# A sparse-attention layer with experts: how block 1's Q, the first key's count, block 0's exact Q and unit 0's first norm are made

**Profile.** How to read it: one execution, slowest core, us unless ns; L and a number is a source line. 1 busy time by engine, 2 the same in 40 slices (tenths; PEclk the granted TensorE clock), 3 DMA queues, 4 the chain that set the end, 5 groups by cost and what they waited for, 6 DMA issues and landing times.

```text
span 138.9 us, 4895 instructions; the slowest of 8 cores (132.4 to 138.9 us)
## 1 busy us (share of the span) xinstructions
PE 120.5 (87%) x2031; PEld 91.5 (66%) x2031; DVE 97.1 (70%) x258; ACT 59.6 (43%) x133; POOL 59.2 (43%) x80
## 2 busy tenths in 40 slices
PE   5779978079999999999989979998997999999920
PEld 1654645056676777677668857787986887978820
DVE  6778467215987997799883993698589318975571
ACT  2323564014456446556481643518493403264100
POOL 8936895701411435324700000056633704497331
PEclk9975799757999999999999999999999999999995
DMA  4780044163222022212000000894000099502002
GB/s 78 183 240 0 8 84 88 30 135 74 61 56 51 20 60 64 61 57 61 7 5 0 5 9 18 133 288 171 5 0 0 5 143 276 190 2 76 0 0 76
DMA packets 13017, 9.79 MB, mean 70 GB/s; under 512 B 6450, under 2 KB 10932, under 8 KB 12996
## 3 DMA queue, kind: packets, MB, share of 16 engines
q1 hardware_dynamic: 12848, 9.28, 27.2%
q10 hardware_dynamic: 148, 0.20, 1.0%
HBM read 7.77 MB, written 0.56 MB: 60 GB/s over the span
## 4 chain that ended last, share of the span: by engine, by line
PE 51%; DVE 15%; DMA 9%; SPq 7%; issue 5%; POOL 5%; ACT 3%; POOLq 1%; DVEq 0%; ACTq 0%
PE bank_b L564 16%; PE bank_o L564 12%; PE bank_kv L564 11%; PE bank_a L564 7%; DMA gate_b<-gate_dram 4%; SPq L404 4%; SPq L410 3%; POOL hid L505 3%; DMA wq_in_sb<-in_wq_t 2%; DMA qbd_bf<-q_bf 2%; PE bank_kv L619 2%; DVE wq_sb L1024 2%; POOL rstd L498 1%; DVE gated_g L1207 1%; DVE gated_u L1210 1%
## 5 line engine op out<-in xcount | busy, mean ns | idle before, releaser
L505 POOL TENSOR_TENSOR hid<-probs,gated_u 128x512 f32<-128x512 f32 x15 | 19.4, 1302 | 38.3 <-ACT probs L962 36.6
L1076 DVE TENSOR_REDUCE rowmax<-bank_a 128x4 bf16<-128x512 f32 x32 | 20.5, 683 | 8.6 <-PE bank_a L564 8.3
L908 ACT ACTIVATE probs<-bank_b 128x512 f32<-128x512 f32 x32 | 17.4, 595 | 13.7 <-PE bank_b L564 13.7
L962 ACT ACTIVATE probs<-gated_g 128x512 f32<-128x512 f32 x16 | 10.1, 628 | 22.0 <-DVE gated_g L1207 21.9
L466 POOL TENSOR_SCALAR perm<-table_later,wins 128x64 f32<-128x64 f32 x12 | 5.4, 447 | 29.0 <-DVE beats L1069 29.0
L564 PE MATMUL bank_b<-qbd_hl,kt_hi 32*128 32x256 f32 x128 | 16.3, 333 | 0.0
L564 PEld LDWEIGHTS bank_kv<-w_sb,hid 128*128 128x128 f32 x108 | 14.3, 191 | 2.1 <-POOL hid L505 0.9
L564 PE MATMUL bank_kv<-w_sb,hid 128*128 128x128 f32 x108 | 15.3, 278 | 0.3 <-POOL hid L505 0.3
L564 PE MATMUL bank_b<-table_first,mask 32*128 32x256 bf16 x56 | 8.1, 285 | 5.6 <-DMA qbd_bf<-q_bf 5.0
L564 PE MATMUL bank_a<-q_hl,w_hi 128*128 128x512 f32 x36 | 12.0, 414 | 0.2 <-DVE gated_u L1210 0.2
L564 PE MATMUL bank_b<-q_hl,w_hi 128*128 128x512 f32 x36 | 12.0, 414 | 0.0
(11 more groups left out here) (155 smaller groups left out, 298.0 us busy)
## 6 DMA issues: line engine op xcount, KB each, us to landing
gate_b<-gate_dram SPq DMA_DIRECT2D x16, 256.0 KB, 7.2
gate_b<-in_w SPq DMA_DIRECT2D x6, 192.0 KB, 2.9
qbd_hl<-q_hl SPq DMA_DIRECT2D x8, 112.0 KB, 2.6
w_sb<-in_w SPq DMA_DIRECT2D x3, 192.0 KB, 2.4
xn_sb<-in_x SPq DMA_DIRECT2D x2, 256.0 KB, 5.7
out_y<-xn_sb SPq DMA_DIRECT2D x4, 128.0 KB, 1.9
xt_sb<-in_x_t SPq DMA_DIRECT2D x2, 192.0 KB, 5.2
table_later<-in_consts SPq DMA_DIRECT2D x1, 224.0 KB, 5.0
```

The lines of the kernel that those rows point to most:

```text
L505: pool.tensor_tensor(hid[:, n % 2, :], silu_g[:, n % 2], gated_u[:, n % 2], ALU.mult).then_inc(routed_ready, 1)
L908: act.activation(probs[:, i % 2, PER_BANK * g:PER_BANK * (g + 1)].rearrange("p h q -> p (h q)"), bank_b[g][:], ACT.Exp, scale=SCALE).then_ ...
L962: act.activation(silu_g[:, n % 2], branch, ACT.Silu).then_inc(silu_done, 1)
L1076: dve.tensor_reduce(rowmax[:, i % 2, g], bank_a[g][:].rearrange("p (a j) -> p a j", a=PAIRS), AX_X, ALU.max).then_inc(max_ready, 1)
```

**Timings so far.**

- median of 3 runs: 141.88 us (140.54 to 142.07)
- profiled execution, its own time: 140.77 us
- span of its slowest core, core 6: 138.9 us (cores 132.4 to 138.9)
- mean granted clock, core 6 and core 1: 0.937 and 0.975
- busy on core 6: PE, DVE, ACT, POOL: 120.5, 97.1, 59.6, 59.2 us
- chain that ended last, by engine: PE 51%, DVE 15%, DMA 9%, SPq 7%

**Reference program.**

```python
# x: (16, 512, 128); 16 heads of 8; each query keeps 64 keys
key_scores = x @ Wks + bks
masked = where(causal, key_scores[:, None, :], -inf)
_, top_k_idx = top_k(masked, 64)
top_k_idx = minimum(top_k_idx, pos[None, :, None])   # early queries repeat keys
logits = einsum('bhtd,bhtkd->bhtk', q, k[gathered]) / sqrt(8)
out = einsum('bhtk,bhtkd->bhtd', softmax(logits), v[gathered])
x = layernorm(x + out @ Wo.T + bo)
scores = softmax(x @ gate_w.T)                       # 8 experts, the best 2 of them
y = shared_expert(x) + sum of chosen experts: (silu(xe @ w1) * (xe @ w3)) @ w2
x = layernorm(x + y)
```

**Patch.**

- Rough Q of block 1 is no longer copied by the queue but multiplied out by GpSimd (`spread_next_bf`); the queue's rough copies start at block 2, and each sequence's exact copies are issued before its rough ones.
- The exact Q has the head outside the block, so that each partition's blocks 1 to 7 are one run of 3,584 bytes.
- The count of block 0's repeated key was a multiplication of the probabilities by GpSimd (`weigh`); now its logarithm is added to the logits by three products for each group of heads, for the three bfloat16 parts of the logarithm.
- Unit 0's first norm moves from ScalarE to GpSimd.
- The first table is smaller, goes by SyncE's queue, and VectorE widens the identity from bfloat16.

```diff
@@ -62,9 +62,10 @@
 WIDE, NARROW = 1, WORD
-FIRST_PARTS = [("ident", P, WIDE), ("before", P, WIDE), ("head", SLOTS, WIDE), ("minus_same", P, NARROW), ("mask0", P, NARROW)]
-LATER_PARTS = [("seen", P, NARROW), ("future", P, NARROW), ("ident_bf", P, NARROW), ("negid", P, NARROW),
-               ("slot", KEEP, WIDE), ("times", QB, WIDE), ("tie_at", EXPERTS * EXPERTS, WIDE)]
+LOG_PARTS = 3
+FIRST_PARTS = [("head", SLOTS, WIDE), ("ident_bf", P, NARROW), ("before", P, NARROW), ("minus_same", P, NARROW), ("mask0", P, NARROW)]
+LATER_PARTS = [("seen", P, NARROW), ("future", P, NARROW), ("slot", KEEP, WIDE), ("negid", P, NARROW)]
+LATER_PARTS += [(f"log_times{n}", P, NARROW) for n in range(LOG_PARTS)] + [("tie_at", EXPERTS * EXPERTS, WIDE)]
 CONST_PARTS = FIRST_PARTS + LATER_PARTS
@@ -76,7 +77,6 @@
     t = {
-        "ident": (r == c),
         "before": (r < c),
@@ -90,11 +90,15 @@
-        "times": np.where(np.arange(QB)[None, :] == r, KEEP - np.arange(QB)[None, :], 1),
-
         "tie_at": np.broadcast_to(-1e-37 * np.tril(np.ones((EXPERTS, EXPERTS)), -1).reshape(1, -1), (P, EXPERTS ** 2)),
...
     }
+
+    left = np.where(c == u, -np.log(KEEP - u) / SCALE, 0.0)
+    for n in range(LOG_PARTS):
+        part = (left.astype(np.float32).view(np.uint32) & np.uint32(0xffff0000)).view(np.float32)
+        t[f"log_times{n}"] = part
+        left = left - part
@@ -125,7 +129,8 @@
                 at += w // per
-        ident = tables["ident"]
+        ident_sb = sb("ident_sb", [P, P])
+        ident = ident_sb[:]
         ident_bf, negid_bf = tables["ident_bf"], tables["negid"]
@@ -157,7 +162,7 @@
-        qbd_hl = sb("qbd_hl", [P, SEQS, NBLK, 2, SLOTS, QB], F32R)
+        qbd_hl = sb("qbd_hl", [P, SEQS, SLOTS, NBLK, 2, QB], F32R)
         qbd_bf = sb("qbd_bf", [P, SEQS, NBLK, SLOTS, QB], BF16)
...
@@ -390,6 +396,7 @@
             sp.dma_start(wq_in_sb[:], wq_t).then_inc(wq_in, 16)
+            sp.dma_start(table_first[:], consts[:, 0:N_FIRST]).then_inc(first_in, 16)
             sp.dma_start(xt_sb[:, 1, tokens(0)], x_t[1][:, tokens(0)]).then_inc(xt_in[1][0], 16)
@@ -399,17 +406,17 @@
             for s in range(SEQS):
-                sp.wait_ge(q_ready, nth_q(s, 1))
-                for h in range(SLOTS):
-                    sp.dma_start(qbd_bf[slot_rows(h), s, FIRST:NBLK, h, :],
-                                 q_bf[slot_rows(h), s, FIRST * QB:T].rearrange("p (k q) -> p k q", q=QB)
-                                 ).then_inc(spread_bf_in[s], 16)
                 sp.wait_ge(q_lo_done, nth_q(s, 1))
...
                 for h in range(SLOTS):
-                    sp.dma_start(qbd_hl[slot_rows(h), s, FIRST:NBLK, :, h, :].rearrange("p k v q -> p (k v) q").bitcast(F32),
-                                 q_hl[slot_rows(h), s, FIRST:NBLK].rearrange("p k v q -> p (k v) q").bitcast(F32)
+                    sp.dma_start(qbd_hl[slot_rows(h), s, h, FIRST:NBLK].rearrange("p k v q -> p (k v q)").bitcast(F32),
+                                 q_hl[slot_rows(h), s, FIRST:NBLK].rearrange("p k v q -> p (k v q)").bitcast(F32)
                                  ).then_inc(spread_hl_in[s], 16)
+                sp.wait_ge(q_ready, nth_q(s, 1))
+                for h in range(SLOTS):
+                    sp.dma_start(qbd_bf[slot_rows(h), s, FIRST_BF:NBLK, h, :],
+                                 q_bf[slot_rows(h), s, FIRST_BF * QB:T].rearrange("p (k q) -> p k q", q=QB)
+                                 ).then_inc(spread_bf_in[s], 16)
             sp.dma_start(wo_sb[:], wo_t).then_inc(wo_in, 16)
@@ -447,7 +454,7 @@
             pool.memset(too_many[:], -(KEEP - 0.5) * BIG).then_inc(half_set, 1)
-            pool.memset(qbd_hl[:, 0, FIRST:NBLK].bitcast(F32), 0.0).then_inc(hl_zeroed, 1)
+            pool.memset(qbd_hl[:, 0, :, FIRST:NBLK].rearrange("p h k v q -> p h (k v q)").bitcast(F32), 0.0).then_inc(hl_zeroed, 1)
             pool.wait_ge(wkvs_in, 16)
@@ -456,7 +463,7 @@
                 pool.tensor_tensor(
-                    qbd_hl[:, s, 0, v], q_hl[:, s, 0, v].unsqueeze(1).to_broadcast(shape),
+                    qbd_hl[:, s, :, 0, v], q_hl[:, s, 0, v].unsqueeze(1).to_broadcast(shape),
                     tables["head"].unsqueeze(2).to_broadcast(shape), ALU.mult).then_inc(qlo_ready if v else qhi_ready, 1)
@@ -475,24 +482,17 @@
-            def weigh(i):
-
-                pool.wait_ge(exp_done, HALVES * i + 2)
-                e = probs[0:QB, i % 2]
-                pool.tensor_tensor(e, e, tables["times"][0:QB, :].unsqueeze(1).to_broadcast([QB, HEADS, QB]),
-                                   ALU.mult).then_inc(weighted, 1)
-
             def shift_of(u, sets, negated, ready, done):
-                pool.wait_ge(negated, u + 1)
+                pool.wait_ge(negated, 1)
                 pool.wait_ge(ready, u + 1)
...
                 pool.wait_ge(moments_ready, per_unit * (u + 1))
-                if sets == 0:
-                    wait(pool, x1_ready, u)
+                if (u, sets) == (1, 0):
+                    pool.wait_ge(x1_ready[0], 1)
                 pool.tensor_tensor(var[:, sets], mv[:, sets, :, 1], eps[:], ALU.add).then_inc(added, 1)
@@ -503,6 +503,14 @@
                 pool.tensor_tensor(hid[:, n % 2, :], silu_g[:, n % 2], gated_u[:, n % 2], ALU.mult).then_inc(routed_ready, 1)
+
+            def spread_next_bf(s):
+
+                shape = [P, SLOTS, QB]
+                pool.wait_ge(q_ready, nth_q(s, 0))
+                pool.tensor_tensor(
+                    qbd_bf[:, s, 1], q_bf[:, s, QB:2 * QB].unsqueeze(1).to_broadcast(shape),
+                    tables["head"].unsqueeze(2).to_broadcast(shape), ALU.mult).then_inc(next_bf_ready, 1)
@@ -523,16 +531,20 @@
                     begin(1)
+                    spread_next_bf(0)
                 if i == 1:
                     spread_values(1, 1)
-                    pool.memset(qbd_hl[:, 1, FIRST:NBLK].bitcast(F32), 0.0).then_inc(hl_zeroed, 1)
+                    spread_next_bf(1)
+                    pool.memset(qbd_hl[:, 1, :, FIRST:NBLK].rearrange("p h k v q -> p h (k v q)").bitcast(F32), 0.0).then_inc(hl_zeroed, 1)
                 if 1 <= i and turn_of(i - 1)[1] + 2 <= NCAND:
                     spread_values(turn_of(i - 1)[0], turn_of(i - 1)[1] + 2)
-                if i in (1, 2):
-                    weigh(i - 1)
                 if i == 12:
                     inverse_deviation(0, 0, mv_ready, UT, var_done, rstd_ready)
-                    shift_of(0, 0, negated, rstd_ready, shift_ready)
+                    pool.wait_ge(rstd_ready, 1)
+                    for t in range(UT):
+                        last = pool.tensor_scalar(x1[:, 0, t, :], z1[:, 0, t, :], mv[:, 0, t, 0:1], rstd[:, 0, t:t + 1],
+                                                  ALU.subtract, ALU.mult)
+                    last.then_inc(x1_ready[0], 1)
                 if i in (3, 4):
@@ -633,6 +645,8 @@
                     pe.wait_ge(qbf_ready, s + 1)
+                elif k < FIRST_BF:
+                    pe.wait_ge(next_bf_ready, s + 1)
                 else:
@@ -671,11 +685,17 @@
                     own = slice(GROUP * (g % 2), GROUP * (g % 2 + 1))
+                    if k == 0:
+                        for part in range(LOG_PARTS):
+                            mm(bank_b[half][:].rearrange("p (h q) -> p h q", q=QB)[:, :, own], tables[f"log_times{part}"][rows, :],
+                               minus_same_bf[rows, own].unsqueeze(1).to_broadcast([GROUP, PER_BANK, GROUP]),
+                               start=first and part == 0, stop=False)
+                        first = False
                     return mm(bank_b[half][:].rearrange("p (h q) -> p h q", q=QB)[:, :, own], mask_of(s, k)[rows, :],
...
                 return mm(bank_b[half][:, SLOTS * QB * (g % 2):SLOTS * QB * (g % 2 + 1)], k_[rows, s, cand_of(k) % KRING, :],
-                          qbd_hl[rows, s, k, v].rearrange("p h q -> p (h q)"), start=False, stop=False)
+                          qbd_hl[rows, s, :, k, v], start=False, stop=False)
@@ -721,8 +741,6 @@
                 pe.wait_ge(exp_done, HALVES * i + 2)
-                if k == 0:
-                    pe.wait_ge(weighted, s + 1)
                 for col in range(2):
@@ -742,7 +760,7 @@
             def turn_x1(u):
-                pe.wait_ge(x1_ready, u + 1)
+                pe.wait_ge(x1_ready[u], 1)
                 if u == 0:
@@ -808,6 +826,7 @@
             pe.wait_ge(first_in, 16)
+            pe.wait_ge(ident_ready, 1)
             turn(0, 1)
@@ -864,7 +883,6 @@
             act.dma_start(bias_rows[0:1, KVS:KVS + C], bq.rearrange("c o -> o c")).then_inc(bias_in, 16)
-            act.dma_start(table_first[:], consts[:, 0:N_FIRST]).then_inc(first_in, 16)
@@ -909,12 +927,12 @@
             def norm1(u):
-                act.wait_ge(shift_ready, u + 1)
+                act.wait_ge(shift_ready, 1)
                 act.wait_ge(rstd_ready, u + 1)
...
                                           scale=rstd[:, 0, t:t + 1])
-                last.then_inc(x1_ready, 1)
```

(23 more changed lines are left out.)

**Forecast.** The first turns were taken as bound by the queue that spreads Q, not TensorE. A gain between core 6's 5 to 6 us and core 1's some 3 gave 141.9 minus 4.5, 137.4 us, range 135.3 to 139.8.

**Outcome.** Change in run time: -3.0%.

The change took the median from 141.21 us to 136.50 us (135.95 to 136.97): ratio 0.970, 95% interval 0.966 to 0.974. The profiled execution took 136.55 us; its slowest core, core 3, has a span of 134.7 us, and the cores lie between 131.5 and 134.7 us, where they lay between 132.4 and 138.9 before. The forecast was 137.4 us, range 135.3 to 139.8. In 14 more executions of the kernel before, the slowest core spanned 137.9 to 141.0 us; in the four after, 134.1 to 135.2.

A forecast was written before the change was run, and what follows sets the result against it.

The forecast's parts named there:

- The copies' landing: Queue spreading Q, core 6: first sequence's exact copy there near 23 us, the second's, eight issues later, near 28.5.
- The extra products: TensorE's block 0 turns: twelve added products of 256 columns each; 24 cost at most 2.5 us, about 1.5 net.
- The first norm on GpSimd: Four operations of about 0.7 us each, from 68.12 to near 71, ahead of the transposition at 72.24: neutral.
- The identity's copy: VectorE's copy of the identity, added by the change, costs about 0.2 us.
- The early core: Core 1, whose wait for the rough copies was shorter: TensorE begins the turn some 3 us earlier.
- between the two cores' gains: Slowest core's gain, set between core 6's 5 to 6 us and core 1's some 3: 141.9 minus 4.5 us.
- The way to a slower result: 192 exact products read scattered runs 0.03 us slower each: 5.8 us against 4.5 gained, 143.2 us; chance of slower 0.06.

**Why the prediction was right, and which steps missed.**

The time lay 0.9 us below the forecast of 137.4 us, well inside the range of 135.3 to 139.8.

**The main cause.** TensorE had waited, on every core, 3.2 to 5.8 us for copies that spread the rough Q; after the change the longest wait there is 1.0 us. Two things were done together for it: GpSimd makes the rough Q of block 1, and the queue issues the exact copies ahead of the rough ones. With the first alone the kernel took 139.82 us against 141.57 us before (ratio 0.990), because TensorE then waited for the exact copies, on the slowest core until 32.14 us, where turn 4 began (turns are counted from 0). With only the order put back in the changed kernel it took 139.14 us (ratio to the kernel before 0.983, against 0.970 for the whole change): TensorE waited for the exact copies again, 0.9 to 1.9 us on seven cores, and turn 4 began at 31.17 us on the slowest. The changed kernel without GpSimd's part was not run; that it is needed is read from the waits before. The forecast had turn 4, which began at 34.37 us on the slowest core before, at 28.5 to 29.5; it came at 29.58.

**The copies' landing.** The forecast put the second sequence's exact copies at 28.5 us, about 1 us too early: TensorE still waited 1.0 us at turn 4 on the slowest core, until 29.58, in which these copies are what fits. This remaining wait also hides small gains: with the counts multiplied by GpSimd again and the 24 extra products left out, the kernel took 136.08 us, which can't be told from 136.50.

**The extra products.** At most 2.5 us in sequence and 1.5 net were forecast; a turn of block 0, up to the subtraction of its row maxima, took 1.36 us without them and 2.03 with them, twice, so 1.3 us. Near the 1.5, and absorbed by the wait that follows.

**The first norm on GpSimd.** Four operations at an estimated 0.7 us took 0.78 each, and ended 0.74 us ahead of the transposition. Neutral, as forecast.

**The identity's copy: missed.** Forecast 0.2 us, from no row; it took 1.44 to 2.75 us over the cores. The step treated VectorE as alone. On core 3 GpSimd was clearing vals, 2.81 us from 5.58 on, and VectorE's widening, begun at 5.72, ended at 8.47, behind it. The Trainium skill, "SBUF — State Buffer", section "SBUF: two separate sides", says that GpSimd's instructions and those of VectorE in modes that use two ports, which its copies and casts can enter, take one pair of ports as an exclusive lock: whichever starts first holds it to its end; the trace agrees, with 8.39 us for the end of the clearing and 8.47 us for the end of the widening. With the identity loaded in float32 and no widening the kernel took 135.70 us, not to be told from 136.50: one core's span fell to 127.7 us, but on four cores the earlier copy of wq was caught in the same way, for up to 2.93 us.

**The early core: missed.** Some 3 us were forecast for core 1, whose wait was shorter. It won nothing: VectorE's reciprocal of turn 2 came at 33.55 us before and at 34.32 after, since that of turn 0 came 5.1 us later. Of these, 1.6 us lie ahead of the widening: the bias rows landed later, and TensorE ended the keys' products at 7.64 us instead of 6.08. Behind the widening the bias addition then ended 2.2 us later in all, at 8.72 instead of 6.54, so that the widening itself cost 0.6. The largest part is 2.9 us of TensorE's own: what it did in 4.19 us before (6.67 to 10.86) took 7.04 us after (8.86 to 15.90), at a granted clock of 1.00 in both; why is not shown. From there to the reciprocal both took 10.6 us, although the extra products are in it, since 1.3 us of waits fell away. The forecast had nothing for this head, the work ahead of turn 0. The time did not suffer, because the slowest core sets it, and the slowest core before had a late head already: on core 6 the copy of wq had been held from 4.85 to 7.42 us, and TensorE's products took the longer time. So the sum "between the two cores' gains" came near the measured 4.7 us by luck: the slowest core gained 4.8 us by turn 4, the early one nothing.

**The way to a slower result.** Scattered reads of the exact Q were the rival. The products with kt_lo take 0.274 us in the median in either layout, and with the old layout put back the kernel took 137.11 us (ratio 0.967, against 0.970): the new layout costs TensorE nothing.

**What to carry to other kernels.**

When a wait for one transfer is removed, look for the next transfer in the same queue: its place in the order decides how much of the wait comes back, so that taking work off the queue and reordering it belong together. On several cores, forecast the core that will be slowest after the change, not an average of cores; this change was worth nearly 5 us to the latest core and nothing to the earliest. Before putting a copy on VectorE, look at what GpSimd does in that very microsecond.

**What the runs showed of the hardware.**

- A wait of TensorE can cost more than its length. Before the change turn 3 took 5.2 us on core 1 (23.67 to 28.87), behind a wait of 2.9 us, and 5.65 us on core 6 (28.66 to 34.31), behind one of 5.0 us, where a turn otherwise takes 3.9; the granted clock was 0.64 in 24 to 28 us on core 1 and 0.50, the lower level of 1.2 GHz, in 28 to 32 us on core 6. With rough block 1 on GpSimd alone a wait of 2.96 us was followed by a turn of 6.71 us, with a granted clock of 0.50 in 32 to 38 us. After the change, behind a wait of 1.05 us on core 3, turn 4 took 3.9 us and the clock in 24 to 36 us was 1.00.
- The granted clock does not tell the whole of TensorE's rate. After the change a product with 257 columns took 0.69 us at 12 to 13 us both on core 6, where the granted clock was 0.50, and on core 1, where it was 1.00; before the change it took 0.43 us on core 1, also at 1.00.
- A queue's issue is not a constant. Four exact copies were issued in 2.4 to 4.9 us over all runs, most steps at about 0.6 us and now and then one at up to 2.5 us; runs of 3,584 bytes instead of 256 did not end these long steps (3.75 us for four on core 3 after the change, one of them 1.93).
- Whether a copy of VectorE is caught by GpSimd's clearing is a matter of tenths of a microsecond: the copy of wq that started at 4.69 us, ahead of a clearing at 5.10, took 0.30 us; one that started at 4.85, behind a clearing at 4.53, took 2.57 us. A lead of 0.03 us in the timeline was not enough: started at 5.46 us, with the clearing at 5.49, it took 2.93 us.
